# The causal mask of an attention layer, moved from a TensorE product into VectorE's pass over the scores

## What was changed

The identity-by-mask product that added the mask into the scores' PSUM bank is gone. One VectorE instruction now adds a mask of w columns (zeros, and the triangle in the last 128), negates, writes the negated scores back into the PSUM bank, and reduces them by the minimum, which is the negated maximum. ScalarE's exponential reads the negated scores with scale -1. The bfloat16 copies of identity and mask are gone; the mask tile is 512 columns wide, its first 384 set to zero at the start.

```diff
-        ident_b = sb("ident_b", [P, P], BF16)
-        mask_b = sb("mask_b", [P, P], BF16)
-        mask_f = sb("mask_f", [P, P])
+        mask_w = sb("mask_w", [P, T])
...
-            for dst, src in ((iota_e[:], iota), (gate_f[:], gate), (mask_f[:], mask)):
+            for dst, src in ((iota_e[:], iota), (gate_f[:], gate), (mask_w[:, T - P:], mask)):
...
                 nc.scalar.activation(prob[:, u % 4, 0:w], sc[u % 2][:, 0:w], ACT.Exp,
-                                     bias=nbias[:, u:u + 1],
+                                     bias=nbias[:, u:u + 1], scale=-1.0,
                                      accum_out=rowsum[:, u:u + 1]).then_inc(s_exp, 1)
...
-                nc.vector.tensor_copy(ident_b[:], ident_f[:])
-                nc.vector.tensor_copy(mask_b[:], mask_f[:]).then_inc(s_tab, 1)
+                nc.vector.memset(mask_w[:, 0:T - P], 0.0).then_inc(s_tab, 1)
...
             def maximum(n, u):
                 dve.wait_ge(s_score, U * n + u + 1)
-                nc.vector.tensor_reduce(nbias[:, u:u + 1], sc[u % 2][:, 0:(u % NT + 1) * P], AX,
-                                        ALU.max, negate=True).then_inc(s_bias, 1)
+
+                w = (u % NT + 1) * P
+                nc.vector.tensor_tensor_reduce(
+                    out=sc[u % 2][:, 0:w], in0=sc[u % 2][:, 0:w], in1=mask_w[:, T - w:], scale=-1.0,
+                    scalar=3e38, op0=ALU.add, op1=ALU.min, accum_out=nbias[:, u:u + 1]).then_inc(s_bias, 1)
...
                 three_pass(sc[u % 2][:, 0:w], [qkT[:, x, r, t * P:(t + 1) * P] for x in range(2)],
-                           [qkT[:, x, 2, 0:w] for x in range(2)], start=True, stop=False)
-                mm(sc[u % 2][:, t * P:w], ident_b[:], mask_b[:], start=False, stop=True)\
+                           [qkT[:, x, 2, 0:w] for x in range(2)], start=True, stop=True)\
                     .then_inc(s_score, 1)
```

## What the kernel has to compute

```python
scores = jnp.einsum('bhqd,bhkd->bhqk', q, k) * scale
mask = jnp.triu(jnp.full((t, t), -jnp.inf, dtype=scores.dtype), k=1)
scores = scores + mask
attn = jax.nn.softmax(scores.astype(jnp.float32), axis=-1).astype(q.dtype)
y = jnp.einsum('bhqk,bhkd->bhqd', attn, v)
```

## Where the time went without the edit

| | us |
|---|---|
| time, median of 3 runs | 1773.13 (1772.74 to 1781.45) |
| the profiled execution: its own time | 1769.23 |
| the profiled execution: span of the trace | 1767.4 |
| busy: TensorE (PE) | 1631.2 (92%) |
| busy: its weight loads (PEld) | 1352.8 (77%) |
| busy: VectorE (DVE) | 1317.7 (75%) |
| busy: ScalarE (ACT) | 1072.8 (61%) |
| busy: GpSimd (POOL) | 908.1 (51%) |

### One profiled run, no edit

One profiled execution on the slowest core, in us unless ns is written; L12 is line 12 of the kernel. 1 busy time (PEld: TensorE's weight loads), 2 busy tenths in 40 slices (PEclk: granted clock), 3 DMA queues, 4 the chain that ended last, 5 costly groups with the idle time before them and its releaser, 6 DMA issues.

```text
span 1767.4 us, 31547 instructions
## 1 busy us (share of the span) xinstructions
PE 1631.2 (92%) x9888; PEld 1352.8 (77%) x9888; DVE 1317.7 (75%) x3520; ACT 1072.8 (61%) x3970; POOL 908.1 (51%) x1253
## 2 busy tenths in 40 slices
PE   4888999999999999899999999989999999999988
PEld 2767777788877887778877788777887788878876
DVE  5778878677777778687776877768778677777755
ACT  2766776656666566656566666756566556666640
POOL 3555556454465455554465454655456454465420
PEclk9999999999999999999999999999999999999998
DMA  3122243022211222112211112112121022211211
GB/s 113 58 95 84 74 150 146 28 72 84 72 61 49 72 72 85 37 49 96 79 54 61 49 72 100 37 57 72 72 85 58 28 72 74 82 49 49 74 47 48
DMA packets 23682, 124.49 MB, mean 70 GB/s; under 512 B 3024, under 2 KB 7520, under 8 KB 10720
## 3 DMA queue, kind: packets, MB, share of 16 engines
q1 hardware_dynamic: 21984, 118.02, 18.7%
q0 software_dynamic: 1536, 4.46, 0.8%
HBM read 105.69 MB, written 16.78 MB: 69 GB/s over the span
## 4 chain that ended last, share of the span: by engine, by line
PE 60%; DVE 16%; POOL 14%; ACT 5%; issue 4%; DMA 0%; SPq 0%; DVEq 0%; POOLq 0%
PE pj L881 8%; PE pj L883 7%; PE pj L882 7%; PE tp L965 6%; PE ov L883 4%; PE ov L882 4%; POOL ropeA L368 3%; PE ov L881 3%; PE tp L945 3%; POOL rms L376 3%; PE sc L883 3%; PE sc L882 3%; PE sc L881 3%; POOL ropeA L385 2%; PE op L881 2%
## 5 line engine op out<-in xcount | busy, mean ns | idle before, releaser
L368 POOL TENSOR_TENSOR ropeA<-ropeA,ropeB 128x384 f32<-128x384 f32 x256 | 259.5, 1014 | 388.5 <-DVE ropeB L643 387.9
L501 ACT ACTIVATE pT<-tp 128x128 fp32r<-128x128 f32 (+3 forms) x512 | 227.5, 444 | 279.2 <-PE tp L965 276.1
L488 ACT ACTIVATE prob<-sc,nbias 128x128 f32<-128x128 f32 (+3 forms) x512 | 271.4, 531 | 198.1 <-DVE nbias L665 192.4
L676 DVE TENSOR_TENSOR pT<-tp,pT 128x128 fp32r<-128x128 f32 (+3 forms) x512 | 248.9, 486 | 158.3 <-ACT pT L501 155.1
L392 POOL TENSOR_SCALAR prob<-prob,rsum 128x128 f32<-128x128 f32 (+3 forms) x384 | 189.6, 497 | 314.7 <-DVE rsum L670 307.7
L665 DVE TENSOR_REDUCE nbias<-sc 128x1 f32<-128x128 f32 (+3 forms) x512 | 239.9, 482 | 87.9 <-PE sc L955 85.7
L965 PE MATMUL tp<-ident_f,prob 128*128 128x128 f32 x1280 | 234.7, 283 | 40.3 <-DVE qkT L656 22.0
L881 PE MATMUL pj<-W,ln1T 128*128 128x512 f32 x512 | 227.1, 444 | 13.6 <-DVE ropeB L643 10.5
L385 POOL TENSOR_TENSOR ropeA<-ropeA,rinv 128x384 f32<-128x384 f32 x256 | 210.9, 844 | 45.9 <-DVE rinv L650 45.2
L965 PEld LDWEIGHTS tp<-ident_f,prob 128*128 128x128 f32 x1280 | 148.4, 141 | 106.7 <-POOL prob L392 51.9
L469 ACT ACTIVATE sq_junk<-pj 128x128 f32<-128x128 f32 x768 | 201.1, 275 | 27.5 <-PE pj L883 25.5
(11 more groups left out here) (120 smaller groups left out, 4143.0 us busy)
## 6 DMA issues: line engine op xcount, KB each, us to landing
W<-w_split SPq DMA_DIRECT2D x58, 1024.0 KB, 4.8
WE<-w_split SPq DMA_DIRECT2D x30, 1024.0 KB, 4.8
w_split<-W SPq DMA_DIRECT2D x8, 1024.0 KB, 6.6
staging<-in_w_slices SPq DMA_DIRECT2D x12, 512.0 KB, 4.4
w_split<-WE SPq DMA_DIRECT2D x4, 1024.0 KB, 5.7
out_h<-h SPq DMA_DIRECT2D x7, 512.0 KB, 3.0
staging<-in_wo SPq DMA_DIRECT2D x4, 512.0 KB, 4.4
emb<-in_table,idx_all POOLq DMA_INDIRECT x32, 3.0
```

The costliest lines, as they stand in the source:

```text
L368: nc.gpsimd.tensor_tensor(ropeA[:, t], ropeA[:, t], ropeB[:, t], ALU.add)\
L488: nc.scalar.activation(prob[:, u % 4, 0:w], sc[u % 2][:, 0:w], ACT.Exp, bias=nbias[:, u:u + 1], accum_out=rowsum[:, u:u + 1]).then_inc(s_e ...
L501: nc.scalar.activation(pT[:, u // NT, 0, 0:t + 1, t * P:(t + 1) * P], tp[u % 2][:, 0:t + 1, :], copy).then_inc(s_pTh, 1)
L676: nc.vector.tensor_tensor(pT[:, r, 1, 0:t + 1, cols], tp[u % 2][:, 0:t + 1, :], raw(pT[:, r, 0, 0:t + 1, cols]), ALU.subtract)\
```

## Forecast, written ahead of the run

The prediction took TensorE's in-order queue as the limit (60% of the chain of waits), with a smaller part set by the engines answering it. Sum: 1773 - 49 (TensorE) + 13 (VectorE) = 1737 us, 8 times in 10 between 1708 and 1772.

## On the chip

Run time went down by 1.2%.

| | before | after |
|---|---|---|
| time, median | 1777.29 us (4 runs, 1772.74 to 1782.34) | 1755.50 us (4 runs, 1753.57 to 1757.56) |
| ratio, 95% interval | | 0.9877 (0.984 to 0.9914) |
| the profiled execution | 1769.23 us | 1753.57 us |

The kernel became 1.2% faster: 22 us by the medians, 15.7 us between the two profiled executions, which both ran at a mean granted TensorE clock of 0.987. The difference between those two numbers goes most likely with the clock of the single runs, as the experiments show. The 1773.13 us that the prediction started from is the median of the first three of the four runs before; the fourth took 1782.34 us.

A forecast was written before the change was run, and what follows sets the result against it.

The forecast's parts named there:

- The pass over the scores runs at full rate: VectorE's masked reduction over 512 columns: expected no change from the plain pass, 687 ns against 684 ns.
- The feared half rate: VectorE's new pass, writing scores back to PSUM, at half rate: 183 us more VectorE, about 1815 us; slower given 0.15.
- VectorE's readout costs 13 us: Row minimum leaving VectorE in its own instruction: bound 156 ns each, 80 us in all, 13 us at 16% share.
- A unit gives TensorE 0.16 us, 82 us in all: Mask product's start to second product behind it on TensorE: 0.39 us instead of 0.23, in each of 512 units.
- 60% of the freed time reaches the end: TensorE's 60% share of the chain of waits, applied to 82 us freed: about 49 us off the end.
- The sum: Whole kernel: 1773 us less 49 for TensorE plus 13 for VectorE gives 1737 us; faster given 0.73.

## Afterwards

### Why the prediction was right in direction and too large in size

**The main cause.** The gain comes from TensorE having 512 products less to run, and VectorE's new pass changes it by nothing that is seen: with the products taken away and VectorE left as it was, the kernel took 0.9879 of the time of before, and the whole change took 0.9877. It is small because TensorE passes much of the freed time waiting for other engines. From a unit's last score product to the second product behind it (a unit is one tile of 128 query rows of one head) TensorE saved 27.0 us in all; the other distances between its starts grew by 11.4 us, and 15.6 us of span are left.

**The pass over the scores runs at full rate: right.** The prediction expected a masked pass to cost what the plain maximum costs. It took 706 ns for 512 columns, the maximum 684 ns. The feared half rate, with 1815 us, did not occur.

**VectorE's readout costs 13 us: too much.** It was put at up to 156 ns and 16% of the chain. It is a separate instruction of 143 ns, 512 of them, but in 395 of them the next instruction on VectorE started within 0.035 us. With the mask products kept and the new pass added alone, the kernel took 1.0035 of the time, about 3 us more when runs at the same granted clock are compared; beside the removed products the cost is not seen. The Trainium skill, page "VectorE: DVE Perf Modes", section "Two Vector instructions with no wait between them", says that an operation which writes out its accumulator is two instructions. The trace agrees: 4031 instructions on VectorE against 3520, which is 512 readouts more and, at the start, one filling with zeros in place of two copies.

**A unit gives TensorE 0.16 us, 82 us in all: the step that failed.** The prediction saw 0.39 us instead of 0.23 us from the mask product's start to the second projection product, and put all of the difference down to the mask product, in every unit. Of that, 0.11 us were the first projection product holding the engine for 0.34 us. It does so after the change as well, 802.94 to 803.28 us, with no mask product in sight: it had waited 0.45 us for VectorE's rotation, and the weight load of the product behind it began only 0.10 us after it. The place was one where the mask product ran while TensorE had to wait anyway: before the change too, that projection began 0.05 us after the rotation had ended. In the 64 units at this place of their group nothing was saved at all, their stretch became 0.06 us longer. Where neither trace shows a wait, the price was 0.12 to 0.13 us at four of the eight places of a group and 0.07 to 0.08 us at the other four, so the size was not far off at the best of them; but over all 512 units the stretches gave 53 ns each, 27.0 us and not 82. Before transposes that need the results of GpSimd, ScalarE or VectorE they gave 12 and -8 ns. Taken away only ahead of projections, 192 of 512, the products gave about 4 us at equal clock, where 0.16 us and the share of 60% would give 18.

**60% of the freed time reaches the end: right for another quantity.** Of 82 us the prediction let 49 through. TensorE's share of the chain does tell how long it was the last engine before the change, but once it is quicker, it waits more: its weight loads waited 69.3 us instead of 51.9 for GpSimd's scaled rows, and 38.6 instead of 17.9 for VectorE's rotation. The prediction had named such waits, but only let them widen its range. With the prices seen where nothing waits, 0.13 us for 256 units and 0.075 us for 256, the products would free an estimated 52 us, and 15.6 us came out of the span: three tenths. Of the 27.0 us that the stretches did save 58% reached the end, close to 60%; but with the mask product taken from two units of each group (the first and the sixth) alone 3.9 of 12.9 us did, 30%, so the share is no rule.

**The sum.** 36 us were predicted, 22 measured by medians, 15.7 between two executions at the same granted clock. The rest of the 22 most likely goes with the clock, as it does with the mask products taken away alone: there the medians are 23 us apart and the runs 17.6 us at equal clock, since the kernel before ran at a mean of 0.983 (29 runs), the one without them at 0.986, and 0.001 of clock goes with 1.6 us in the runs of before. Why the kernel without them was granted more is open. That 36 came so close to 22 is in part luck: TensorE's 49 us were too many, VectorE's 13 us, which were hardly there, took a part of that back, and the clock most likely added some us to the measured side.

### What to carry to other kernels

A product that stands next to a wait has no price of its own: before pricing it from the starts around it, see what the product behind it was waiting for, and take the price from several places, those with a wait and those without. On an engine that answers others in a fixed order, an engine's share of the chain tells how long it was the last one before the change, and not how much of its lost work will reach the end: the waits that it will then meet decide that. A mask that rides in a pass which VectorE makes anyway was nearly free here, about 3 of 1780 us, even with a separate readout.

### What the runs showed of the hardware that was not expected

**The mask product held its successor.** It is 128 columns wide and stood 0.04 us ahead of the next start (808.58 to 808.62 us), yet cost 0.12 us, as the product behind it kept the engine 0.20 instead of 0.12 us. The weight loads of the kernel before in that stretch:

```profile
808.34 0.19 PEld L883 LDWEIGHTS sc<-qkT 128*128 128x128 f32 x1
808.57 0.10 PEld L955 LDWEIGHTS sc<-mask_b,ident_b 128*128 128x128 bf16 x1
808.58 0.20 PEld L881 LDWEIGHTS op<-wo_s,yT 128*128 128x128 f32 x1
808.70 0.19 PEld L882 LDWEIGHTS op<-wo_s,yT 128*128 128x128 f32 x1
```

The load for the last score product starts at 808.34, 0.12 us before that product; the mask's starts at 808.57, with its product, and the loads behind it are late with it. All 512 mask loads of this trace begin within 0.02 us of their products. Before 256 of them the load side sat idle, 55.8 us in all, with nothing to wait for that the profile shows:

```profile
PEld sc L955 <- issue: 55.8, 256, 0.5
```

The Trainium skill, page "TensorE: Matmul & The Clock Gate", section "Step-by-step: what each phase is for", tells of weight loads that are pulled ahead of products in flight. The float32 loads here do go ahead, by 0.12 us at 808.34; the mask's bfloat16 load did not. Whether its type is the reason was not tried.

**The clock fell behind the router's products in one traced execution and not in another.** Windows around these products (window in us, its length, busy us and instructions of each engine, then PEclk, DMA share, GB/s), first of the kernel before and then of the one with the mask product taken from units 0 and 5 of each group:

```profile
530.00:560.00 30.00, 27.60 (x180) 23.14 (x180) 19.28 (x65) 17.63 (x65) 13.08 (x18) 1.00 0.10 36
```

```profile
530.00:560.00 30.00, 27.54 (x159) 22.39 (x158) 17.19 (x58) 15.82 (x61) 13.12 (x18) 0.89 0.11 36
```

In the second, the timeline shows what TensorE did before the clock fell, products of 8 columns started every 0.11 us, and what the fall cost:

```profile
539.21 0.25 PE L882 MATMUL op<-gate_s,ln2T 128*128 128x8 f32 x1
539.32 0.29 PE L883 MATMUL op<-gate_s,ln2T 128*128 128x8 f32 x1
539.54 2.07 PE L911 MATMUL ov<-loraB,loraT 16*128 16x256 f32 x4
...
542.45 0.63 PE L882 MATMUL sc<-qkT 128*128 128x512 f32 x1
542.88 0.63 PE L883 MATMUL sc<-qkT 128*128 128x512 f32 x1
543.31 0.33 PE L956 MATMUL sc<-mask_b,ident_b 128*128 128x128 bf16 x1
```

At the lower of the two levels (1.2 GHz instead of 2.4) products of 512 columns start 0.43 us apart instead of 0.23. The kernel before has the same router products there and kept the full clock in this window of its profiled execution (1.00); the changed kernel had 0.94 in it. What decides it is open.
